# Expert matmuls as three float32r products of rounded and remaining parts, in a two-layer transformer kernel

### Which function is being tuned?

```python
x = x + _layernorm(_L0_attn_ref(_layernorm(x), ...))   # 16 heads, causal
x = x + _layernorm(_L0_ffn_ref(_layernorm(x), ...))    # experts
x = x + _layernorm(_L1_attn_ref(_layernorm(x), ...))   # 16 heads, causal, with position bias
x = x + _layernorm(_L1_ffn_ref(_layernorm(x), ...))    # linear, binarised weights

# in _L0_ffn_ref, E, H, I, TOPK = 16, 256, 176, 4, all in float32
gate = jax.lax.ragged_dot(xs, jnp.swapaxes(gate_weight, 1, 2), group_sizes)
up = jax.lax.ragged_dot(xs, jnp.swapaxes(up_weight, 1, 2), group_sizes)
h_act = jax.nn.silu(gate) * up
down = jax.lax.ragged_dot(h_act, jnp.swapaxes(down_weight, 1, 2), group_sizes)
out = jnp.zeros((n_tokens, h), hidden_states.dtype).at[tok].add(down * w_sorted[:, None])
```

### What does the change do?

Every float32 operand of the experts' matmuls becomes two float32r tiles: a rounded part, written by a copy, and the operand less that part, written by a subtraction. Each matmul becomes three: rounded x rounded, rounded x rest, rest x rounded. ScalarE rounds the weights and hiddenT, GpSimd subtracts for the weights, VectorE subtracts for hiddenT and does both for the tokens. The memory of the attention's prob is shared with the split tiles (prob's allocation ends before theirs), and a new room holds gated, hidden and hiddenT. A load now waits for the splits of the chunk that had the slot. GpSimd's work of the surrounding stages is placed between the chunks' splits.

```diff
--- before.py
+++ after.py
@@ -17,6 +17,7 @@
 
 F32 = mybir.dt.float32
 BF16 = mybir.dt.bfloat16
+F32R = mybir.dt.float32r
 I32 = mybir.dt.int32
 ALU = mybir.AluOpType
 ACT = mybir.ActivationFunctionType
@@ -295,7 +296,6 @@
             kT=sb("kT", [P, NG, S // C, GH, C], BF16),
             qk32=sb("qk32", [P, 4, C]),
             scratch=sb("scratch", [P, 2 * len(qk_order(0)) * PARTS * C // 4]),
-            prob=sb("prob", [P, PROBS, GH, C]),
             tops=sb("tops", [P, most, 2, CT, GH]),
             rest=sb("rest", [P, most, CT, GH]),
             topp=sb("topp", [P, most, PARTS, GH, CT], BF16),
@@ -308,6 +308,12 @@
             shifted_done=sem("shifted_done"), shifted_count=0,
         )
 
+        with nc.sbuf_tensor("prob", [P, PROBS, GH, C], F32) as prob:
+            t["prob"] = prob
+        t["split_room"] = sb("split_room", [P, 2 * 2 * 2 * DC * P + 3 * 2 * D + 3 * 2 * MT_TILES * P])
+        t["x_parts"] = sb("x_parts", [P, 2, DC * MT_TILES * P])
+        t["plain_room"] = sb("plain_room", [P, 3 * 2 * MT_TILES * P + MT_TILES * D])
+
         t["headsT"] = t["norm"][:].rearrange("p u s d -> p (u s d)").rearrange("p (q c t) -> p q c t", q=2, c=DC)
         t["denT"] = t["normT"][:].rearrange("p q (c t) -> p q c t", c=DC)
         t["heads"] = t["qk32"]
@@ -326,16 +332,20 @@
             at = at.bitcast(dt) if dt != F32 else at
             return at.rearrange("p (i d) -> p i d", d=shape[1]) if len(shape) > 1 else at
 
-        tokens, probs = MT_TILES * P, t["prob"][:].rearrange("p n h c -> p (n h c)")
+        tokens = MT_TILES * P
         t["y_room"] = place(t["scratch"], P, [4, D])
         room[0] = HALF * PARTS * C // 2
         t["expert_owners"] = place(t["scratch"], PARTS * NE, [CHUNKS * P], BF16)
         t["expert_shareT"] = place(t["scratch"], PARTS * NE, [tokens], BF16)
         t["w_down"] = [place(t["scratch"], P, [D]) for _ in range(IN_FLIGHT)]
         room[0] = 0
-        for name, slots in (("gated", 2), ("hidden", 2), ("hiddenT", 3)):
-            t["expert_" + name] = place(probs, P, [slots, tokens])
-        t["expert_y"] = place(probs, P, [MT_TILES, D])
+        for name, slots in (("gated", 2), ("hidden", 2), ("hiddenT", 2)):
+            t["expert_" + name] = place(t["plain_room"], P, [slots, tokens])
+        t["expert_y"] = place(t["plain_room"], P, [MT_TILES, D])
+        room[0] = 0
+        for name, slots, size in (("in_high", 2, 2 * DC * P), ("in_low", 2, 2 * DC * P), ("down_high", 3, D), ("down_low", 3, D),
+                                  ("hidden_high", 3, tokens), ("hidden_low", 3, tokens)):
+            t["expert_" + name] = place(t["split_room"], P, [slots, size])
         room[0] = 0
         t["linear_norm"], t["linear_y"], t["linear_normT"] = (place(t["scratch"], P, shape) for shape in (
             [4, D], [4, D], [4, DC * P]))
@@ -1241,7 +1251,9 @@
     x, norm, normT, psum, ident = t["x"], t["norm"], t["normT"], t["psum"], t["ident"]
     w_in, w_down = t["w_in"], t["w_down"]
     nt, tokens, chunks, slots = MT_TILES, MT_TILES * P, CHUNKS, IN_FLIGHT
-    xT = normT[:, 0, 0:DC * tokens].rearrange("p (c t) -> p c t", c=DC)
+    x_high, x_low = (t["x_parts"][:, part].rearrange("p (c t) -> p c t", c=DC) for part in range(2))
+    in_high, in_low, down_high, down_low, hidden_high, hidden_low = (t["expert_" + name] for name in (
+        "in_high", "in_low", "down_high", "down_low", "hidden_high", "hidden_low"))
     products, sums = psum[:, 0:3, :].rearrange("p b (w t) -> p b w t", w=2), psum[:, 7, :].rearrange("p (s d) -> p s d", d=D)
     shares = psum[:, 3:5, 0:tokens]
 
@@ -1249,8 +1261,9 @@
     owners, shareT, gated, hidden, hiddenT, y = (t["expert_" + name] for name in (
         "owners", "shareT", "gated", "hidden", "hiddenT", "y"))
     ln = Normalise(nc, sem, t, AT_EXPERTS, "e")
-    in_arrived = [sem(f"e_in_arrived{i}") for i in range(slots)]
-    down_arrived = [sem(f"e_down_arrived{i}") for i in range(slots)]
+    weights_arrived = [sem(f"e_weights_arrived{i}") for i in range(slots)]
+    weights_rounded, weights_split, hidden_rounded, hidden_split = (sem("e_" + name) for name in (
+        "weights_rounded", "weights_split", "hidden_rounded", "hidden_split"))
     (owners_loaded, norm_done, transposed, normT_done, share_turned, shareT_done, in_made, share_made, gate_done,
      hidden_done, act_done, down_done, binary_turned, binaryT_done, sums_left, x_done) = (sem("e_" + name) for name in (
          "owners_loaded", "norm_done", "transposed", "normT_done", "share_turned", "shareT_done", "in_made",
@@ -1259,8 +1272,43 @@
     t.update(sums_left=sums_left)
 
     def load(sp, f):
-        sp.dma_start(w_in[f % slots], io["w_in"][f]).then_inc(in_arrived[f % slots], 16)
-        sp.dma_start(w_down[f % slots], io["w_down"][f]).then_inc(down_arrived[f % slots], 16)
+        sp.dma_start(w_in[f % slots], io["w_in"][f]).then_inc(weights_arrived[f % slots], 16)
+        sp.dma_start(w_down[f % slots], io["w_down"][f]).then_inc(weights_arrived[f % slots], 16)
+
+    def flat(w):
+        return w.rearrange("p w c f -> p (w c f)")
+
+    def round_weights(act, f):
+
+        act.wait_ge(weights_arrived[f % slots], 32 * (f // slots + 1))
+        if f >= 2:
+            act.wait_ge(in_made, f - 1)
+        nc.scalar.copy(in_high[:, f % 2].bitcast(F32R), flat(w_in[f % slots])).then_inc(weights_rounded, 1)
+        if f >= 3:
+            act.wait_ge(down_done, f - 2)
+        nc.scalar.copy(down_high[:, f % 3].bitcast(F32R), w_down[f % slots]).then_inc(weights_rounded, 1)
+
+    def round_hidden(act, f):
+
+        act.wait_ge(act_done, f + 1)
+        if f >= 3:
+            act.wait_ge(down_done, f - 2)
+        nc.scalar.copy(hidden_high[:, f % 3].bitcast(F32R), hiddenT[:, f % 2]).then_inc(hidden_rounded, 1)
+
+    def split_weights(pool, f):
+
+        pool.wait_ge(weights_rounded, 2 * f + 1)
+        nc.gpsimd.tensor_tensor(in_low[:, f % 2].bitcast(F32R), flat(w_in[f % slots]), in_high[:, f % 2], ALU.subtract)\
+            .then_inc(weights_split, 1)
+        pool.wait_ge(weights_rounded, 2 * f + 2)
+        nc.gpsimd.tensor_tensor(down_low[:, f % 3].bitcast(F32R), w_down[f % slots], down_high[:, f % 3], ALU.subtract)\
+            .then_inc(weights_split, 1)
+
+    def split_hidden(dve, f):
+
+        dve.wait_ge(hidden_rounded, f + 1)
+        nc.vector.tensor_tensor(hidden_low[:, f % 3].bitcast(F32R), hiddenT[:, f % 2], hidden_high[:, f % 3], ALU.subtract)\
+            .then_inc(hidden_split, 1)
 
     def preload(sp):
 
@@ -1280,8 +1328,7 @@
 
     def sync(sp):
         for f in range(slots, chunks):
-            sp.wait_ge(in_made, f - slots + 1)
-            sp.wait_ge(down_done, f - slots + 1)
+            sp.wait_ge(weights_split, 2 * (f - slots + 1))
             load(sp, f)
             if f == AT_PROJECT - 2:
                 project1.rows(sp)
@@ -1289,19 +1336,31 @@
             project1.beside(sp, i)
 
     def gpsimd(pool):
-        out0.scale(pool, 1)
-        for i in (2, 3):
-            out0.root(pool, i)
-        project1.norm.root(pool, 4, 4, 4)
-        project1.norm.root(pool, 2, 2, 6)
+        for f in range(chunks):
+            split_weights(pool, f)
+            if f == AT_INVERT + 1:
+                out0.scale(pool, 1)
+            if f == AT_MOMENTS + 1:
+                for i in (2, 3):
+                    out0.root(pool, i)
+            if f == AT_NEXT + 2:
+                project1.norm.root(pool, 4, 4, 4)
+                project1.norm.root(pool, 2, 2, 6)
         ln.root(pool, 0, nt, 2 * nt)
 
     def scalar(act):
+        act.wait_ge(t["heads_left0"], len(tasks_of(0)))
+        act.wait_ge(out0.prob_used, out0.blocks)
+        for f in range(2):
+            round_weights(act, f)
         for f in range(chunks):
             act.wait_ge(in_made, f + 1)
             if f >= 2:
                 act.wait_ge(hidden_done, f - 1)
             nc.scalar.activation(gated[:, f % 2], products[:, f % 3, 0], ACT.Silu).then_inc(gate_done, 1)
+            if f + 2 < chunks:
+                round_weights(act, f + 2)
+            round_hidden(act, f)
             if f == AT_PROJECT:
                 project1.copy(act, 0)
             if 0 < f - AT_PROJECT <= BESIDE:
@@ -1324,7 +1383,11 @@
         for s in range(nt):
             ln.apply(norm[:, 0, s, :], x[:, s, :], s).then_inc(norm_done, 1)
         dve.wait_ge(transposed, 1)
-        nc.vector.tensor_copy(normT[:, 0, 0:DC * tokens], turned[:, 0:DC * tokens]).then_inc(normT_done, 1)
+        dve.wait_ge(out0.prob_used, out0.blocks)
+        nc.vector.tensor_copy(t["x_parts"][:, 0].bitcast(F32R), turned[:, 0:DC * tokens]).then_inc(normT_done, 1)
+        dve.wait_ge(normT_done, 1)
+        nc.vector.tensor_tensor(t["x_parts"][:, 1].bitcast(F32R), turned[:, 0:DC * tokens],
+                                t["x_parts"][:, 0], ALU.subtract).then_inc(normT_done, 1)
         for f in range(chunks):
             if f == AT_INVERT:
                 out0.invert(dve, 1)
@@ -1352,9 +1415,10 @@
```

(27 more changed lines are left out.)

### What did one profiled run look like?

The page is one execution under the profiler, slowest core; times in us unless marked ns, Lnnn a source line. Parts: engine busy times, 40 slices in busy tenths (PEclk is TensorE's granted clock), DMA queues, the critical chain, the costliest instruction groups (busy, mean ns, idle before and its releaser), DMA issues.

```text
span 459.3 us, 6001 instructions; the slowest of 8 cores (431.2 to 459.3 us)
## 1 busy us (share of the span) xinstructions
PE 370.5 (81%) x2073; PEld 186.0 (40%) x2073; DVE 272.8 (59%) x821; ACT 164.8 (36%) x328; POOL 96.8 (21%) x176
## 2 busy tenths in 40 slices
PE   0699599389799999899899929997775599899652
PEld 0455144134234233234668717675511244434431
DVE  1666978378878888204424712438859569931552
ACT  1244045146164656576210102212112346667111
POOL 1423124476051102312221100001202100000163
PEclk9988558658678888799999969999865779999957
DMA  7035976900000140100062852334543700000001
GB/s 201 25 87 156 165 182 117 224 30 17 4 17 1 40 138 10 51 15 2 18 175 78 153 80 74 100 111 94 136 117 83 145 1 1 2 2 2 0 1 46
DMA packets 29791, 33.29 MB, mean 72 GB/s; under 512 B 9758, under 2 KB 22750, under 8 KB 29743
## 3 DMA queue, kind: packets, MB, share of 16 engines
q1 hardware_dynamic: 21725, 25.27, 22.4%
q0 software_dynamic: 7424, 7.49, 8.2%
q10 hardware_dynamic: 612, 0.15, 0.1%
HBM read 23.62 MB, written 4.78 MB: 62 GB/s over the span
## 4 chain that ended last, share of the span: by engine, by line
PE 61%; DVE 17%; DMA 13%; ACT 3%; POOL 3%; issue 2%; SPq 0%; POOLq 0%; DVEq 0%
PE psum L968 12%; PE psum L954 11%; PE psum L935 10%; PE psum L1393 8%; PE psum L812 6%; DVE psum L1028 6%; DMA w_qkv<-in_w_in 5%; PE psum L1412 4%; DMA qT<-topT 3%; PE psum L1201 3%; DMA kT<-k_parts 2%; PE psum L957 2%; ACT prob L999 2%; DMA x<-in_x 2%; PE psum L826 2%
## 5 line engine op out<-in xcount | busy, mean ns | idle before, releaser
L999 ACT ACTIVATE prob<-psum 128x512 f32<-128x512 f32 (+3 forms) x240 | 120.0, 560 | 122.6 <-PE psum L957 94.4
L935 PE MATMUL psum<-kT,qT 96*128 96x512 bf16 (+5 forms) x288 | 96.7, 406 | 19.9 <-DVE tops L1028 9.7
L1028 DVE CUSTOM_DVE_ANT_0 psum<-psum,mask_row 128x256 f32<-128x256 f32 (+3 forms) x192 | 93.1, 543 | 30.6 <-PE psum L935 29.8
L954 PE MATMUL psum<-qT,kT 99*128 99x512 bf16 (+11 forms) x320 | 92.7, 353 | 10.4 <-DMA qT<-topT 8.3
L968 PE MATMUL psum<-prob,val 128*32 128x512 f32 (+7 forms) x640 | 70.0, 516 | 0.0
L1032 DVE TENSOR_REDUCE tops<-psum 128x1 f32<-128x512 f32 x96 | 62.0, 685 | 11.3 <-PE psum L935 10.2
L935 PEld LDWEIGHTS psum<-kT,qT 96*128 96x128 bf16 (+1 forms) x288 | 26.5, 108 | 84.9 <-DVE tops L1028 39.3
L954 PEld LDWEIGHTS psum<-qT,kT 99*128 99x128 bf16 (+1 forms) x320 | 33.0, 105 | 50.6 <-ACT prob L999 26.1
L957 PE MATMUL psum<-unseen,ident_b 128*128 128x128 bf16 (+1 forms) x256 | 48.7, 223 | 0.0
L415 POOL TENSOR_SCALAR shifted<-moments 128x1 f32<-128x1 f32 (+2 forms) x23 | 5.5, 241 | 167.6 <-DVE moments L402 167.2
L1393 PE MATMUL psum<-normT,w_qkv 128*128 128x256 f32 x128 | 32.7, 400 | 10.0 <-DMA w_qkv<-in_w_in 9.9
(11 more groups left out here) (102 smaller groups left out, 364.4 us busy)
## 6 DMA issues: line engine op xcount, KB each, us to landing
w_qkv<-in_w_in SPq DMA_DIRECT2D x16, 256.0 KB, 2.8
scratch<-in_w_down SPq DMA_DIRECT2D x22, 128.0 KB, 2.8
k_parts<-scratch POOLq DMA_DIRECT2D x9, 192.0 KB, 6.8
kT<-k_parts POOLq DMA_DIRECT2D x9, 192.0 KB, 5.1
w_qkv<-in_w_qkv SPq DMA_DIRECT2D x2, 768.0 KB, 10.4
kT<-scratch SPq DMA_DIRECT2D x24, 64.0 KB, 3.8
w_ffn<-in_w_in SPq DMA_DIRECT2D x6, 256.0 KB, 2.8
q_parts<-scratch SPq DMA_DIRECT2D x6, 192.0 KB, 7.8
```

Of the source, the lines that this page charges most:

```text
L935: last = nc.tensor.matmul(bank[:, i * keys:(i + 1) * keys], qT[0:rows, g, qc, h, j * P:(j + 1) * P], kT[0:rows, g, k0 // C, h, k0 % C:k0 % ...
L954: last = nc.tensor.matmul(to, kT[0:rows_max, g, kb // CT, h, kb % CT * P:(kb % CT + 1) * P], qT[0:rows_max, g, qc, h, q0 - qc * C:q1 - qc ...
L999: nc.scalar.activation(prob[:, v % PROBS, h0:h0 + count, 0:q1 - q0], scores[:, e % DEPTH, 0:count * (q1 - q0)].rearrange("p (h q) -> p h q ...
L1028: last = nc.vector.tensor_tensor_reduce(cols, cols, t["mask_row"][:, layer, C - keys:C], 1.0, 2 * MASKED, ALU.add, ALU.max, accum_out=tops ...
```

### What were the times without the change?

| | |
|---|---|
| median time | 462.52 us |
| profiled execution, slowest core (core 6), span | 459.3 us |
| spans of the eight cores | 431.2 to 459.3 us |
| TensorE matmuls busy | 370.5 us (81%) |
| VectorE busy | 272.8 us (59%) |
| ScalarE busy | 164.8 us (36%) |
| GpSimd busy | 96.8 us (21%) |
| chain that ended last | PE 61%, DVE 17%, DMA 13% |
| first gate_up to the end of the last down | 220.8 to 308.3 us |

### What did the forecast say?

TensorE bounded the expert chunks before; afterwards a loop through down, ScalarE and VectorE would set them. Loop 9.5, round trip 7.5, projection 3.5, less 8 for weights and 4 for hidden products: +8.5 us, 470 us, between 455 and 484.

### Did it help?

New time over old: 1.0533, so slower.

The changed kernel takes 486.1 us (median of 4 runs, 481.89 to 487.42) where the kernel before takes 462.2 us (one run more than in the 462.52 of above): a ratio of 1.0533, 95% interval 1.0437 to 1.0628. It is slower by 5%, and 2 us above the range that was forecast.

The account below looks back on a forecast made before the run.

Parts of the forecast that it names:

- A ring through down, ScalarE and VectorE: Experts' chunks: rounding w_down for chunk f+2 waits for down(f-1); about 3.45 us a chunk, 0.45 more, +9.5 us over 21.
- In that ring VectorE would take 3 x 0.42 us: Experts' chunks: VectorE's two products and the new subtraction take 0.42 us each within the loop's 3.05 us before latencies.
- GpSimd's round trip of the inverses: GpSimd, between two splits: a trip of 10.9 us, with some 3.4 us of slack, costs about +7.5 us.
- ScalarE's work for the second attention's projection: ScalarE, experts' stage: its projection work enters the loop and costs about +3.5 us.
- The products of other stages that TensorE ran on the path: TensorE, experts' stage: these products, some 4 us on the path before, now mostly hide, -4 us.
- A float32r pass would take 107 ns: TensorE, experts' matmuls: 256 columns stream in half of 216 ns, so TensorE needs about 2.1 us a chunk.
- Earlier requests: Weight loads, experts' stage: weights are requested earlier, so perhaps 7 to 9 us of the 12.32 us wait go.
- The start would be about even: Start of the experts' stage: GpSimd's first split is late, but the chunks behind it catch up; no net cost.
- The slower side: Whole kernel: the change makes it slower; chance 0.61, against 0.2 for faster and 0.19 for within one per cent.
- The other side that was named: Whole kernel: loop near 3.0 us, long wait and cold chunk gone, round trip hidden; about 452 us; faster had chance 0.2.

Follow-up runs that it names:

- both repairs: Changed kernel with four slots for the split w_down and the inverses' round trip in three parts: 445.5 us, ratio 0.9856 to the kernel before.

### Why the prediction had the side right and the size wrong

The main cause, outright: the split w_down has only three slots, so ScalarE's copy for chunk f+2 waits for down(f-1), and since ScalarE works in order, the copy of hiddenT and silu stand behind it. With VectorE's three steps this ties each down to the one before it in a ring of 3.4 us, and of 4.26 us where VectorE's subtraction meets GpSimd's; a chunk took 3.00 us before. A fourth slot alone took the experts' stage from 111.6 to 84.8 us and the kernel from 1.053 to 0.996 of the time before. The second cause is GpSimd's round trip of the softmax inverses between two splits: cut into parts, it gave back 9.3 us of the stage.

The prediction was 470 us, 455 to 484; 486.1 was measured, +24 us instead of +8.5. Step by step:

- *A ring through down, ScalarE and VectorE would set the chunk at about 3.45 us, +9.5 us.* The mechanism was right. Undisturbed, the ring took 3.37 us (with GpSimd's subtractions cut to one column).
- *In that ring VectorE would take 3 x 0.42 us, the subtraction as long as each of the two products beside it.* This is the step that failed. The products took 0.42 us; the subtraction took 1.30 or more in 12 chunks of the profiled core, 20.0 us for 21 instead of 21 x 0.42 = 8.8, so the sum left out up to 11.2 us of ring. Its length follows GpSimd: 0.42 us in all 22 chunks when GpSimd's subtraction was cut to one column, and 1.30, ending 0.28 us behind GpSimd's, when it fell beside it. With that cut the stage was 16.5 us shorter, GpSimd's own time included. The products, which have one operand in PSUM, kept their 0.42 us also where they began inside a GpSimd subtraction. The price was taken from rows of instructions with a PSUM operand, for one whose operands are both in SBUF. The Trainium skill, in SBUF — State Buffer, Who interferes with whom, says that a VectorE instruction with two SBUF inputs contends with a GpSimd instruction that reads SBUF, that the port pair they share is "an exclusive lock", and that the order of issue decides who blocks. By that rule the subtraction, issued at 254.36 beside GpSimd's of 254.12 to 255.38, would last the rest of GpSimd's and its own 0.42, 1.44 us, an estimate; the trace has 1.30, so it agrees but for 0.14 us.
- *GpSimd's round trip of the inverses would cost 7.5 us.* TensorE waited 9.5 us for the split behind it, and cutting the trip into parts shortened the stage by 9.3 us: right in kind, 2 us too small. A slow gate_up follows the wait: the granted clock was 0.50 from 241 to 249 us, where it was 1.00 from 222 to 255 us before, and the 12 passes took 2.93 us against 1.59 in the chunk of 252 us. 0.5 and 1.0 of this scale are TensorE's levels of 1.2 and 2.4 GHz.
- *ScalarE's work for the second attention's projection would enter the ring, +3.5 us.* It put silu off by 0.9, 0.7 and 1.1 us, 2.8 in all. VectorE's work for the same projection entered too, which the sum had at nothing: it put the first product off by 0.9 and 2.5 us, 3.4 in all, and its longest instruction there, of two SBUF tiles beside a GpSimd subtraction, took 1.63 us.
- *The products of other stages that TensorE ran on the path would mostly hide, -4 us.* The largest, two groups of the first attention's output projection, didn't: they stand ahead of a gate_up in TensorE's order, and the downs around them were 8.06 us apart where 4.26 was the rule, in part because TensorE ran at a granted clock of 0.55 to 0.60 there. Two groups of transposes hid (4.27 and 3.37 us from down to down). The two groups of the next projection stood in gaps of 6.86 and 5.27 us, in which the runs don't separate them from the other engines' work and the clock.
- *A float32r pass would take 107 ns.* From the start of a gate_up's 12 passes to the share product behind them is 1.53 us, 128 ns a pass. Three passes then are 384 ns against 432 for the two of float32. TensorE's own chunk is 2.56 us and not 2.1. This hardly matters to the time: with plain float32 matmuls of the same tiles the kernel was as slow (1.0538 of the kernel before, stage 111.3 us).
- *Earlier requests would take 7 to 9 us off a wait of 12.32 us for weights.* 12.32 us is the load's piece of the chain; TensorE itself stood idle for 9.0 us of it. That wait is gone: the load that is queued behind the next layer's rows still lands 13.8 us after its issue, but ScalarE waited just 1.0 us for it. A longer chunk leaves a load more time as well, so the changed kernel alone doesn't show which of the two did it. With both repairs and plain float32 matmuls, so with a chunk of 3.00 us as before, the stage is 77.5 us against 86.8, and ScalarE's waits for weights are 2.3 and 2.9 us on two of the eight cores and 0.6 us or less on the others, where before TensorE waited 8.9 us or more on every core. The earlier loads were not tried alone.
- *The start would be about even.* It was: 220.8 us before and 221.7 after, on the profiled cores.

The slower side had the larger chance because of the ring and the round trip, and both were there, so the side was right for its reasons. The other side that was named, about 452 us if the ring closed faster and the round trip hid, is about what the repaired kernel does (0.9856 of the time before, 0.9756 to 0.9955, which is 456 us where the kernel before takes 462.2), but it took the two repairs.

### What carries over to other kernels?

When a change adds a step between engines, write the ring out: which buffer's release does the step wait for, and what stands behind it on an engine that works in order? Here one more slot for two tiles took 27 us off the stage, and the speed of the matmuls decided nothing. Price a VectorE instruction by rows with its operands in the same memories, and look at what GpSimd does meanwhile. Look also for work of other stages that stands between the ring's steps on an engine. Before an engine becomes a producer on the path, take out of its order whatever waits for a transfer: issue, go on, and come back for the result.

### What did the runs show of the hardware?

- VectorE's subtraction of two SBUF tiles of 128x256 took 0.42 us alone and 1.30 to 1.48 us beside a GpSimd subtraction of 128x512; GpSimd's took 1.25 us alone and 1.26 to 1.27 beside it in the chunks shown. With both repairs GpSimd lost time too: its 128x256 subtraction took 0.85 us in the mean of 22, where it was 0.74 in the changed kernel. VectorE's products with one PSUM operand took 0.42 us in both cases.
- A float32r pass of 256 columns came every 128 ns, a float32 matmul's two passes every 216 ns each. Splitting a float32 matmul into three float32r ones gained 0.44 us of TensorE per chunk (2.56 against 3.00), and of that only 0.5 us of stage in all 22 chunks was left once the ring was open.
- Writing float32r cost ScalarE and VectorE next to nothing: ScalarE's copy of 128x256 to float32r took 0.40 us where silu of the same size, written as float32, took 0.38, and VectorE's subtraction took 0.42 as its products did.
